# Query-key products from rounded halves stacked along the contraction, laid out by DMA through memory

**Profiler page.** How to read it: one execution, slowest core, us unless ns; L and a number is a source line. 1 busy time by engine, 2 the same in 40 slices (tenths; PEclk the granted TensorE clock), 3 DMA queues, 4 the chain that set the end, 5 groups by cost and what they waited for, 6 DMA issues and landing times.

```text
span 165.2 us, 3468 instructions
## 1 busy us (share of the span) xinstructions
PE 146.9 (89%) x1145; PEld 106.6 (65%) x1145; DVE 112.1 (68%) x334; ACT 108.2 (65%) x228; POOL 103.0 (62%) x106
## 2 busy tenths in 40 slices
PE   6778789899998899999969969969959999999991
PEld 2244577677767677677747646557847888887830
DVE  2569278988899979797799988632289354553701
ACT  3263828495767778796654587287988887877801
POOL 8706662222560908749999298659756897987910
PEclk9999999999999999999999999999999999999999
DMA  5978990000000000000000000000000993994202
GB/s 152 288 195 274 275 250 12 0 6 0 4 0 0 4 0 0 4 2 0 4 2 4 2 0 0 2 0 0 4 0 20 248 223 92 235 228 119 63 1 64
DMA packets 10864, 11.47 MB, mean 69 GB/s; under 512 B 1200, under 2 KB 7360, under 8 KB 10848
## 3 DMA queue, kind: packets, MB, share of 16 engines
q1 hardware_dynamic: 10608, 10.69, 25.3%
q10 hardware_dynamic: 240, 0.57, 1.2%
HBM read 10.14 MB, written 1.11 MB: 68 GB/s over the span
## 4 chain that ended last, share of the span: by engine, by line
PE 48%; DVE 24%; POOL 8%; issue 7%; ACT 5%; DMA 4%; ACTq 1%; DVEq 0%; POOLq 0%
PE pQK L889 4%; DMA spread<-consts 4%; DVE C L1211 3%; PE pE L1005 3%; PE pE L1006 2%; PE pE L866 2%; PE pE L1007 2%; PE pT L1033 2%; PE pT L1035 2%; PE pT L1034 2%; PE pH L1033 2%; DVE Mrow L1169 2%; DVE vw L1202 2%; PE pH L1035 2%; PE pH L1034 2%
## 5 line engine op out<-in xcount | busy, mean ns | idle before, releaser
L449 POOL TENSOR_SCALAR_AFFINE_SELECT D<-D 128x1024 f32<-128x1024 f32 x16 | 18.1, 1129 | 26.7 <-ACT D L619 26.7
L1211 DVE TENSOR_TENSOR C<-pQK,D 128x1024 f32<-128x1024 f32 x16 | 19.4, 1213 | 6.2 <-POOL D L449 3.8
L706 ACT ACTIVATE sel<-spares 128x512 fp32r<-128x512 f32 x29 | 18.2, 627 | 4.3 <-PE pH L1035 2.4
L619 ACT ACTIVATE D<-pE 128x1024 f32<-128x1024 f32 x16 | 16.3, 1016 | 6.8 <-PE pE L870 6.7
L889 PE MATMUL pQK<-qT,keys 32*128 32x128 f32 x256 | 18.6, 282 | 1.3 <-DVE C L1211 0.7
L1348 DVE TENSOR_TENSOR spares<-pQK,spares 128x512 f32<-128x512 f32 x16 | 10.9, 684 | 12.2 <-ACT spares L696 8.0
L889 PEld LDWEIGHTS pQK<-qT,keys 32*128 32x128 f32 x256 | 15.7, 186 | 4.9 <-issue 4.9
L504 POOL TENSOR_TENSOR Mst<-spares,sel 128x512 fp32r<-128x512 f32 x10 | 13.0, 1305 | 5.7 <-ACT sel L706 5.7
L504 POOL TENSOR_TENSOR Gst<-spares,sel 128x512 fp32r<-128x512 f32 x10 | 12.9, 1294 | 3.1 <-ACT sel L706 2.8
L866 PE MATMUL pE<-sel,Gst 128*128 128x256 f32 x64 | 11.8, 306 | 2.7 <-DVE Gst L1173 2.1
L866 PEld LDWEIGHTS pE<-sel,Gst 128*128 128x128 f32 x64 | 8.6, 188 | 5.2 <-DVE Gst L1173 3.6
(11 more groups left out here) (201 smaller groups left out, 397.3 us busy)
## 6 DMA issues: line engine op xcount, KB each, us to landing
keys<-gate_rows_hbm SPq DMA_DIRECT2D x8, 256.0 KB, 5.5
x_sb<-x SPq DMA_DIRECT2D x4, 256.0 KB, 5.1
ctxT<-ctx_cols SPq DMA_DIRECT2D x4, 256.0 KB, 4.9
ctx_sb<-ctx_rows SPq DMA_DIRECT2D x4, 256.0 KB, 5.3
keys<-ctx_cols SPq DMA_DIRECT2D x32, 32.0 KB, 3.7
D<-gate_rows_hbm SPq DMA_DIRECT2D x4, 256.0 KB, 4.3
C<-gate_rows_hbm SPq DMA_DIRECT2D x4, 256.0 KB, 7.1
out<-spares SPq DMA_DIRECT2D x3, 256.0 KB, 5.8
```

Of the source, the lines that this page charges most:

```text
L449: nc.gpsimd.affine_select(out=d, in_=d, pattern=[[0, UHEADS * TILES], [1, P]], compare_op=ALU.is_ge, fill=0.0, base=0, channel_multiplier= ...
L619: nc.scalar.activation(D[:, u % 2, :, :, :].rearrange("p h k s -> p (h k s)"), pE[:, :, :, :].rearrange("p h k s -> p (h k s)"), ACT.Exp). ...
L706: nc.scalar.activation(gact_hi[n % 3], gact[n % 4], ACT.Copy).then_inc(gact_hi_ready, 1)
L1211: nc.vector.tensor_tensor(C[:, u % 2, :, :, :].rearrange(flat), pQK[:, :, :, :].rearrange(flat), D[:, u % 2, :, :, :].rearrange(flat), ALU ...
```

**Starting point.**

| what | value |
|---|---|
| time, median of 3 | 166.95 us (166.94 to 168.11) |
| profiled execution: time, span | 166.88 us, 165.2 us |
| TensorE matmul, busy | 146.9 us, 89% |
| VectorE, ScalarE, GpSimd, busy | 112.1, 108.2, 103.0 us |
| 44 to 62 us, of 18: TensorE, VectorE, ScalarE, GpSimd | 16.64, 16.54, 13.10, 8.43 us |
| 80 to 98 us, of 18: TensorE, VectorE, ScalarE, GpSimd | 14.96, 16.19, 11.13, 13.94 us |
| DMA moved | 11.47 MB |
| chain of waits by engine | TensorE 48%, VectorE 24%, GpSimd 8%, issue 7%, ScalarE 5%, DMA 4% |

**Reference program.**

```python
# attention, per sequence and head; q is layernorm(x), k and v are the context
ig, fg = gate_in @ igate_w.T + igate_b, gate_in @ fgate_w.T + fgate_b
log_f_cum = cumsum(log_sigmoid(fg))
log_D = where(ltr, log_f_cum[s] - log_f_cum[t] + ig[t], -inf)
D = exp(log_D - max(log_D))
C = (q @ k.T / sqrt(16)) * D
h = (C / (max(abs(sum(C)), exp(-max_log_D)) + eps)) @ v
x = x + headnorm(h) * norm_w
# feed-forward: 2 shared experts and the top 4 of 16 routed ones, hidden width 64
x = x + shared(layernorm(x)) + routed(layernorm(x))
```

**Modification.** Pair 0 is as before. For pairs 1 to 3, queries (scaled) and keys are each split into a rounded half and a remainder, in the float32r type: ScalarE writes the rounded half, GpSimd the remainder. SyncE writes each half twice to a buffer in memory, with four places of 16 rows for each head: high, low, high, low for keys and high, high, low, low for queries. GpSimd's queue then reads them back, two heads on 128 partitions; the queries of the two heads lie in separate columns with zeros opposite. One float32r matmul of 128 rows of contraction and 256 columns gives two heads of one tile, the sum of all four products of halves; a unit has 4 in place of 16. The loads of key copies for pairs 1 to 3 go. In the prologue GpSimd and VectorE zero the query stacks, the statistics of pair 1 come earlier on VectorE, queries and gates of pair 1 come ahead of or between the exponents of units 0 and 1, decay(0) ahead of the row factors, and one warming matmul goes. Some buffers of the feed-forward part now share room with those of attention.

```diff
...
-        keys = sb("keys", [P, 2, NT * P])
-        spares = sb("spares", [P, 12 * PTOK])
+        x2hi = sb("x2hi", [P, NT * P], F32R)
+        x2lo = sb("x2lo", [P, NT * P], F32R)
+        key_hi, key_lo = x2hi[:, 2 * PTOK:3 * PTOK], x2hi[:, 3 * PTOK:4 * PTOK]
+        query_hi, query_lo = x2lo[:, 2 * PTOK:3 * PTOK], x2lo[:, 3 * PTOK:4 * PTOK]
+        key_stack = sb("key_stack", [P, 2, GROUPS, PTOK], F32R)
+        query_room = sb("query_room", [P, 16 * PTOK], F32R)
+        halves_hbm = nc.dram_tensor("halves_hbm", (2, PAIRS, HEADS, 4, HD, PTOK), F32, kind="Internal").ap()
...
         x2hat = sb("x2hat", [P, 2, PTILES, DIM])
+        keys = x2hat[:, :, :, :].rearrange("p e k d -> p e (k d)")
         x2T = sb("x2T", [P, PTOK])
-        x2hi = sb("x2hi", [P, NT * P], F32R)
-        x2lo = sb("x2lo", [P, NT * P], F32R)
         rmax = sb("rmax", [P, PTILES])
...
-            def load_keys(i):
-                sp.wait_ge(keys_zeroed, min(i, 1) + 1)
-                cols = slice(i * PTOK, (i + 1) * PTOK)
+            def load_keys():
+                sp.wait_ge(keys_zeroed, 1)
                 for head in range(HEADS):
                     rows = slice(head * HD, (head + 1) * HD)
-                    sp.dma_start(keys[rows, head % 2, cols], ctx_cols[rows, cols]).then_inc(keys_loaded[i], 16)
+                    sp.dma_start(keys[rows, head % 2, :], ctx_cols[rows, 0:PTOK]).then_inc(keys_loaded, 16)
+            def write_queries(i):
+                to = halves_hbm[1, i]
+                sp.wait_ge(query_hi_ready, i)
+                for slot in (0, 1):
+                    sp.dma_start(to[:, slot, :, :], query_hi[:, :].bitcast(F32)).then_inc(queries_out[i - 1], 16)
+                sp.wait_ge(query_lo_ready, i)
+                for slot in (2, 3):
+                    sp.dma_start(to[:, slot, :, :], query_lo[:, :].bitcast(F32)).then_inc(queries_out[i - 1], 16)
+            def write_keys(i):
+                to = halves_hbm[0, i]
+                sp.wait_ge(key_hi_ready, i)
+                for slot in (0, 2):
+                    sp.dma_start(to[:, slot, :, :], key_hi[:, :].bitcast(F32)).then_inc(keys_out[i - 1], 16)
+                sp.wait_ge(key_lo_ready, i)
+                for slot in (1, 3):
+                    sp.dma_start(to[:, slot, :, :], key_lo[:, :].bitcast(F32)).then_inc(keys_out[i - 1], 16)
...
             load_x(1)
-            load_keys(0)
+            load_keys()
             load_ctx(1)
-            load_keys(1)
+            load_x(2)
+            load_ctx(2)
             sp.dma_start(up_sb[:, :], up_w).then_inc(weights_loaded, 16)
             sp.dma_start(down_sb[:, :, :], down_w).then_inc(weights_loaded, 16)
+            load_x(3)
+            load_ctx(3)
+            write_keys(1)
+            write_queries(1)
             for i in range(2, PAIRS):
-                load_x(i)
-                load_ctx(i)
-                load_keys(i)
+                write_queries(i)
+                write_keys(i)
...
+            def low_queries(i):
+                pool.wait_ge(query_hi_ready, i)
+                if i >= 2:
+                    pool.wait_ge(queries_out[i - 2], 64)
+                nc.gpsimd.tensor_tensor(query_lo[:, :], qT[:, i % 2, :], query_hi[:, :].bitcast(F32),
+                                        ALU.subtract).then_inc(query_lo_ready, 1)
+            def low_keys(i):
+                pool.wait_ge(key_hi_ready, i)
+                if i >= 2:
+                    pool.wait_ge(keys_out[i - 2], 64)
+                nc.gpsimd.tensor_tensor(key_lo[:, :], ctxT[:, i * PTOK:(i + 1) * PTOK], key_hi[:, :].bitcast(F32),
+                                        ALU.subtract).then_inc(key_lo_ready, 1)
+            def stack_queries(i):
+                pool.wait_ge(queries_out[i - 1], 64)
+                pool.wait_ge(stacks_zeroed, 2)
+                if i >= 3:
+                    pool.wait_ge(QK_in_psum, 4 * (i - 1))
+                for a in range(2):
+                    nc.gpsimd.dma_start(query_stack[i % 2][64 * a:64 * a + 64, :, a, :],
+                                        halves_hbm[1, i].rearrange("(g a) x d t -> a (x d) g t", a=2)[a]
+                                        ).then_inc(queries_stacked[i - 1], 16)
+            def stack_keys(i):
+                pool.wait_ge(keys_out[i - 1], 64)
+                if i >= 3:
+                    pool.wait_ge(QK_in_psum, 4 * (i - 1))
+                nc.gpsimd.dma_start(key_stack[:, i % 2, :, :],
+                                    halves_hbm[0, i].rearrange("(g a) x d t -> (a x d) g t", a=2)
+                                    ).then_inc(keys_stacked[i - 1], 16)
             def second_pair_norm():
...
-            nc.gpsimd.memset(keys[:, :, 0:PTOK], 0.0).then_inc(keys_zeroed, 1)
+            nc.gpsimd.memset(keys[:, :, :], 0.0).then_inc(keys_zeroed, 1)
             nc.gpsimd.memset(Gst[:, :, :].bitcast(F32), 0.0)
...
             nc.gpsimd.memset(vx[:, :, :, :, HD:HD + 1], 1.0).then_inc(vx_zeroed, 1)
-            nc.gpsimd.memset(keys[:, :, PTOK:], 0.0).then_inc(keys_zeroed, 1)
+            nc.gpsimd.memset(query_stack[1].bitcast(F32), 0.0)
             values(0)
+            nc.gpsimd.memset(query_stack[0][:, 3:4, :, :].bitcast(F32), 0.0).then_inc(stacks_zeroed, 1)
             second_pair_norm()
             causal(0)
-            values(1)
+            low_keys(1)
             for v in range(SLOTS):
...
                     causal(v + 1)
+                if r == 0 and i + 1 < PAIRS:
+                    low_queries(i + 1)
                 if v == 0:
+                    values(1)
+                if v == 1:
+                    stack_keys(1)
+                if r == 1 and 1 <= i and i + 1 < PAIRS:
+                    low_keys(i + 1)
+                if r == 1 and i + 1 < PAIRS:
+                    stack_queries(i + 1)
+                if r == 2 and 1 <= i and i + 1 < PAIRS:
+                    stack_keys(i + 1)
+                if v == 2:
                     nc.gpsimd.memset(gateT[:, :].bitcast(F32), 0.0).then_inc(pool_consts, 1)
...
+            def high_queries(i):
+                if i >= 2:
+                    act_e.wait_ge(queries_out[i - 2], 64)
+                nc.scalar.activation(query_hi[:, :], pS[:, :], ACT.Copy, scale=HD ** -0.5).then_inc(query_hi_ready, 1)
+            def high_keys(i):
+                act_e.wait_ge(ctxT_loaded[i], 16)
+                if i >= 2:
+                    act_e.wait_ge(keys_out[i - 2], 64)
+                nc.scalar.activation(key_hi[:, :], ctxT[:, i * PTOK:(i + 1) * PTOK], ACT.Copy).then_inc(key_hi_ready, 1)
             def take_gates(i):
...
             take_queries(0)
+            first_rstd(1)
             take_gates(0)
-            first_rstd(1)
             high_rows(0)
+            take_queries(1)
+            high_queries(1)
+            decay(0)
             token_factors(0)
-            decay(0)
             query_factors()
-            take_queries(1)
+            high_keys(1)
             for v in range(SLOTS):
...
                         second_norm(j, range(PTILES))
-                if r == 1 and i + 1 < PAIRS:
+                if r == (1 if i else 0) and i + 1 < PAIRS:
                     take_gates(i + 1)
...
                     take_queries(i + 1)
+                    high_queries(i + 1)
+                if r == 1 and 1 <= i and i + 1 < PAIRS:
+                    high_keys(i + 1)
                 if r == 3 and i + 2 < PAIRS:
...
                     pe.wait_ge(qT_ready, i + 1)
+                    pe.wait_ge(query_hi_ready, i)
                 bank = gates_psum(i)
...
                 a = b * SEQ
-                pe.wait_ge(qT_ready, i + 1)
-                pe.wait_ge(keys_loaded[i], 16 * HEADS)
                 if u:
                     pe.wait_ge(C_ready, u)
-                for e in range(2):
-                    for k in range(TILES):
-                        for group in range(2):
-                            rows = slice((2 * q + group) * 32, (2 * q + group + 1) * 32)
+                if i == 0:
+                    pe.wait_ge(qT_ready, i + 1)
+                    pe.wait_ge(keys_loaded, 16 * HEADS)
+                    for e in range(2):
+                        for k in range(TILES):
+                            for group in range(2):
+                                rows = slice((2 * q + group) * 32, (2 * q + group + 1) * 32)
+                                t = (bb * TILES + k) * P
+                                last = nc.tensor.matmul(pQK[:, 2 * group + e, k, :], keys[rows, e, a + k * P:a + (k + 1) * P],
+                                                        qT[rows, i % 2, t:t + P], start=True, stop=True,
+                                                        skip_group_check=True)
+                else:
+                    pe.wait_ge(queries_stacked[i - 1], 32)
+                    pe.wait_ge(keys_stacked[i - 1], 16)
+                    for group in range(2):
+                        g = 2 * q + group
```

(48 more changed lines are left out.)

**After the run.** New time over old: 1.212, so slower.

The change makes the kernel slower: 202.82 us against 167.53 us for the kernel before (medians of four runs each), a ratio of 1.212 (95% interval 1.206 to 1.218). The profiled execution took 203.21 us, with a span of 201.5 us.

What follows compares the result with a forecast made beforehand. Between 23 and 66 us TensorE was taken to bound the kernel, VectorE close behind. With 12 us lost waiting for stacks against 5 gained, 167 + 7 = 174 us, range 162 to 187.

Steps and rivals of the forecast that it cites:

- That TensorE would wait for the stacks ahead of each pair, and that the kernel would be slower: Ahead of pairs 1 to 3, TensorE stands still for stacks coming through memory; slower by over 1% had chance 0.65.
- The size of the waits, 2 + 5 + 5 = 12 us: TensorE stands still 2 us in pair 1, where writes follow the loads, and some 5 us each in pairs 2 and 3.
- the gain of 5 us: Expected saving set against the 12 us lost: 3 us from shorter score products and about 2 us in the prologue.
- the sum: Pair 2's keys: remainder ready about 47.6 us, low half's writes end near 51, stacking read near 57; products wanted at 51.
- The width of the writes: Writes of the low half: 0.5 MB in 1.8 us plus 1.5 for landing, from best slices of 275 to 288 GB/s.
- nearer 186: Side case: writes, whose target has an outer dimension of 8, use half of the DMA engines; time in us, no chance given.
- The reads at 3.6 us for a megabyte plus landing: Transfers of pairs 1 to 3: a megabyte takes 3.6 us or more, plus landing (1.9 us for a lone 128 KB store).
- The gain of 3 us from shorter products, and of 2 us in the prologue: Products save 0.6 us in each of twelve units, counted as 3 us; prologue's moved statistics, exponentials and gate products about 2.

**Why the prediction was right in its direction and wrong in its size.**

The main cause of the slowdown is the way of the halves through memory: TensorE waits 9.7, 11.1 and 10.3 us for the stacks of pairs 1, 2 and 3. With that way left out (zeroed stacks, the rounding and the remainders kept) the ratio to the kernel before falls from 1.212 to 1.024, 31 us less.

- **That TensorE would wait for the stacks ahead of each pair, and that the kernel would be slower:** right, with the mechanism as told. Rounding, remainder, write and read follow one another, and they begin one or two units of work ahead of the products that need them.
- **The size of the waits, 2 + 5 + 5 = 12 us:** wrong; they were 31.0 us. This is the step that put the time out of the range of 162 to 187 us: of the 29 us between 174 and 202.8 us the way through memory is some 19 (31.4 us by the ratio with the slow clock behind the waits, in place of 12); the gain of 5 us that came out as a loss of 4, told below, is the other 9. For pair 2 the sum gave 3.3 us from the keys' remainder to the end of its writes; it was 8.4 us, from 59.5 us to the read's issue at 67.91. Two things were missing in it.
- **The width of the writes:** the sum took the full DMA rate (1.8 us for 0.5 MB). They ran at a DMA share of 0.52 and 187 GB/s. With the target in memory laid out as 128 even rows in place of 8 by 16, and the bytes and steps the same, the share was 0.90 at 292 GB/s and the kernel took 190.1 us, 12.8 us less by the ratio. The Trainium skill (DMA: Bandwidth & Descriptors, "Why a DMA increments its semaphore by 16 and not by 1") states that a transfer is spread over the largest number of engines up to 16 that divides the slowest dimension of both sides, here 8; the trace agrees. The prediction had half of the engines as a side case, "nearer 186"; that too was 17 us short.
- **What else is on the DMA engines:** the sum took the keys' low half alone. With wide writes it still took 6.4 us from pair 2's remainder to the end of its writes, in place of 3.3, while the 1 MB read of the same pair's queries ran beside them. With the keys of pairs 2 and 3 moved about a pair earlier as well the kernel took 180.9 us, 10 us less by the ratio. That is an earlier start and less sharing at once, and the runs don't split the two.
- **The reads at 3.6 us for a megabyte plus landing:** too short. The key stacks of 1 MB landed 7.7 us after issue, with wide writes 6.0 us. Moving the reads from GpSimd's queue to SyncE's brought 188.1 us against 190.1, so the kind of queue is a small part at most.
- **The clock:** not in the sum. In each wait the granted clock fell to 0.50, the 1.2 GHz level, and stayed there for 5 to 9 us of work after it; products that take 0.75 us took 1.2. From the products of a pair's first unit to those of its second TensorE took 7.2, 7.2 and 9.0 us, and 4.9 us each time where useless matmuls filled the waits, 8.6 us in all. With the fillers the kernel took 197.6 us, 5 us less by the ratio, though they ran on past the end of the waits; that profiled execution was also 1.5 us ahead before the first filler. All of this comes on top of the waits themselves. Short waits can cost the clock too: behind a wait of 1.6 us for VectorE it was 0.50 from 60 to 62 us in the run with fillers, and behind one of the same length it stayed at 1.00 in the kernel after.
- **The gain of 3 us from shorter products, and of 2 us in the prologue:** wrong as a sum. The products shrank by 0.4 us a unit (0.75 against 1.16); the prediction counted 0.6, where its own rows (0.68 against 1.16) gave 0.48. With the way through memory left out the kernel took 171.5 us, still 2.4% slower than before; with the rounding on ScalarE and the remainders on GpSimd gone too it took 165.5 us, 1.6% faster. So arithmetic and prologue are worth some 2.7 us, not 5, and the added rounding and remainders cost 0.040 of the ratio, 6.8 us, which the sum had at nothing. VectorE, busy 7.59 of 8 us around the pair's turn before, is where it shows: beside GpSimd's work its shift took 0.92 us (0.15), its last row step 1.20 (0.42); TensorE then waited 2.5 us for the exponents' input and lost its clock as well. That VectorE's and GpSimd's steps slow each other through shared ports is an explanation that fits; the runs show that the steps were longer beside GpSimd's work and short again without the added work, and don't split this from the later start that ScalarE's rounding brings. The Trainium skill (GPSIMD Engine Reference, "Key points") states that GpSimd shares its interfaces to SBUF (the on-chip memory) with VectorE and contends with VectorE instructions that have two SBUF inputs; the durations above agree.
- **The prologue:** in the kernel after, unit 1's products ran at 22.98 us, later than the 21.10 us of before. GpSimd's norm of pair 1, now beside VectorE's casts and row steps, took 5.38 us against 3.54, TensorE waited 2.4 us for it, and the clock fell to 0.50 there as well in the profiled execution. With rounding and remainders left out pair 1's first products came 0.7 us earlier than before.

One after another, in ratios: width of the writes 0.076, keys moved a pair earlier 0.060, the rest of the way through memory 0.051, rounding and remainders 0.040, less 0.016 that arithmetic and prologue bring. In another order the shares would differ. The rest of the way is the queries' chain and what the transfers themselves take; no run splits it.

**What to carry to other kernels.**

Write down a chain through memory step by step with its start, and compare its end with the moment at which its result is wanted. A step that stands early in the program still starts only when its inputs are there. Add what else the DMA engines carry at that time: here the keys' writes took twice the time of the sum beside the queries' read. Look at the outer dimension on both sides of every transfer, since the same bytes moved at a DMA share of 0.90 in place of 0.52 with 128 even rows. Each of the three long waits of TensorE had a price behind it, 2.3 to 4.1 us of extra time at half clock. And a wait for a transfer in an engine's ordered list holds back that engine's other steps.

**What the runs showed that was not expected.**

- A short wait for VectorE can cost TensorE its clock: with the way through memory left out, at a turn of pairs, TensorE idled 2.5 us and ran the next exponents at 1.22 us in place of 0.74, and the whole stretch took 20.3 us against 18.6. The shorter products are not the reason: with rounding and remainders gone too they are as short, and the stretch took 17.2 us at full clock.
- GpSimd's wait for a write held back TensorE: with wide writes and the keys moved earlier, GpSimd stood 5.47 us ahead of its read of pair 3's queries, its causal step came 7.7 us after its input was ready, and VectorE's product of it was what released TensorE.
- DMA moved more than the 288 GB/s of the best slice before: 373 and 382 GB/s in two stretches of 2 us of the kernel after (14 to 18 us, loads), and 364 GB/s in one with wide writes (26 to 28 us). The rate of 275 to 288 that the prediction took was no ceiling; the waits were long all the same.
- Small steps of VectorE are not constant: 0.15 or 0.92 us for 128x4 elements.
